# Cross attention: the queries of two heads side by side in one bank, their second copy made by transfers within SBUF

### Which function is being tuned?

```python
def _mha(x, y, wq, wk, wv, li1_w, li1_b, ...):
    xn = _ln(x, lnx_g, lnx_b)
    yn = _ln(y, lny_g, lny_b)
    q = jnp.einsum('bsc,hcd->bhsd', xn, wq)
    k = jnp.einsum('btc,hcd->bhtd', yn, wk)
    v = jnp.einsum('btc,hcd->bhtd', yn, wv)
    a = jax.nn.softmax(jnp.einsum('bhsd,bhtd->bhst', q, k) * D ** (-0.5), axis=-1)
    o = jnp.einsum('bhst,bhtd->bhsd', a, v)
    o = o.transpose(0, 2, 1, 3).reshape(x.shape[0], x.shape[1], H * D)
    x_out = x + o @ li1_w + li1_b
    ...
return x + _mha(x, ee, a2_wq, a2_wk, a2_wv, ..., causal=False)
```

### What does the change do?

The queries of two batch rows come in two items ("both") in place of four. An item has four pairs of heads; each head of a pair has 64 columns of weights and goes to 64 rows of the bank, one head to the lower rows and the next to the upper ones. ScalarE and VectorE write the high and the low part of each half of the bank, and eight transfers from SBUF to SBUF copy every head's query to the other 64 partitions; TensorE waits for them before it takes the next batch row's maxima. The items stand behind the sums of tiles 4 and 6 of every even batch row, "turn" always stands ahead of the last tile's sums, and the "rest" items stand behind the sums of tiles 4 and 8. The loops over passes are written out on all engines.

```diff
+        both = [("both", k) for k in range(2)]
+        heads = lambda t, slot, r, k: t[CY * r:CY * r + CY, slot:slot + 2, :].rearrange("p b (q r s) -> p q b r s", r=2, s=S)[:, 4 * k:4 * k + 4, :, r, :]
         score = []
         for q in range(2):
-            score += [("long", k) for k in range(4 * q, 4 * q + 4)] + [("short", 4 * q), ("short", 4 * q + 2), ("rest", q)]
+            score += [("long", k) for k in range(4 * q, 4 * q + 4)] + [("short", 4 * q), ("short", 4 * q + 2)]
+        rest = [("rest", q) for q in range(2)]
...
-        first = turn + query + score[:6] + [("turn2", 0), ("turn2", 1)] + score[6:] + rows
+        first = turn + query + score[:6] + rest[:1] + [("turn2", 0), ("turn2", 1)] + rest[1:] + score[6:] + rows
...
             if ahead1:
-                for j, (m, late) in enumerate(((1, 0), (1, 0), (1, 1), (1, 0), (2, 0), (1, 0), (1, 0), (1, 0), (1, 0), (1, 0), (2, 0))):
-                    n = sum(len(t) for t in before + behind)
-                    before[j] += score[n:n + m]
-                    behind[j] += score[n + m:n + m + late]
-                assert sum(len(t) for t in before + behind) == len(score)
+                for j in range(2):
+                    before[j].append(score[j])
+                before[2].append(score[2])
+                behind[2].append(score[3])
+                for j in range(3, 11):
+                    before[j].append(score[j + 1])
+                behind[4] += rest[:1]
+                behind[8] += rest[1:]
                 before[11] += rows
             if ahead2:
+                before[12] += turn
                 if i % 2 == 0:
-                    behind[10] += turn + query[:1]
-                    before[12] += query[1:3]
-                    behind[12] += query[3:]
-                else:
-                    before[12] += turn
+                    behind[4] += both[:1]
+                    behind[6] += both[1:]
             return list(zip(before, behind))
...
         ITEMS = sum(slots(item) for i in range(HB) for step in schedule(i, False) for item in step[0] + step[1])
-        QUERIES, FIRST = 4 * (HB // 2), sum(slots(item) for item in first)
+        QUERIES, FIRST = 2 * 2 * (HB // 2), sum(slots(item) for item in first)
...
                         if not (last and i >= HB - 2):
                             context.load(sp, g * HB + (i + 2), slot_of(i + 2))
+                            if i % 2 == 0:
+                                sp.wait_ge(queries_ready, g * (HB // 2) + (i // 2 + 1))
+                                for t in (q_hi, q_lo):
+                                    for r in range(2):
+                                        v = lambda rows: t[CY * rows:CY * rows + CY, slot_of(i + 2):slot_of(i + 2) + 2, :].rearrange("p b (q r s) -> p b q r s", r=2, s=S)[:, :, :, r, :]
+                                        for b in range(2):
+                                            sp.dma_start(v(1 - r)[:, b, :, :], v(r)[:, b, :, :]).then_inc(queries_in, 16)
                         if not (last and i == HB - 1):
                             place_max(g * HB + (i + 1), slot_of(i + 1))
 
-                with sp.Fori(0, PASSES - 1) as g:
+                for g in range(0, PASSES - 1):
...
+                    elif kind == "both":
+
+                        for r in range(2):
+                            dve.wait_ge(hi_done, ring.queries + 1)
+                            ring.queries += 1
+                            last = nc.vector.tensor_tensor(heads(q_lo, slot, r, item[1]), bank[CY * r:CY * r + CY, :].rearrange("p (q b s) -> p q b s", q=4, b=2),
+                                                           heads(q_hi, slot, r, item[1]), ALU.subtract)
+                            if r == 0:
+                                last.then_inc(half_done, 1)
...
+                    if kind == "both" and item[1] == 1:
+                        dve.wait_ge(half_done, ring.queries // 2 - 2)
+                        dve.wait_ge(ring_done, ring.base + (n + 1))
+                        dve.sem_inc(queries_ready, 1)
...
+                def high_both(n, base, k, slot):
+
+                    act.wait_ge(ring_filled, base + (n + 1))
+                    for r in range(2):
+                        act.copy(heads(q_hi, slot, r, k), ps[CY * r:CY * r + CY, RING + n % 3, :].rearrange("p (q b s) -> p q b s", q=4, b=2)).then_inc(hi_done, 1)
...
-                                if item[0] == "query":
-                                    high(n, ring.base, item[1], slot_of(i + 2))
+                                if item[0] == "both":
+                                    high_both(n, ring.base, item[1], slot_of(i + 2))
...
+                    elif kind == "both":
+                        for q in range(4):
+                            for r in range(2):
+                                last = nc.tensor.matmul(bank[CY * r:CY * r + CY, P * q:P * q + P], w["query_fold"][:, 8 * item[1] + 2 * q + r, 0, :],
+                                                        w["xqT"][:, bass.ds(x * S, 2 * S)], start=True, stop=True)
...
                         for j, (early, late) in enumerate(schedule(i, last)):
                             scores(x, i, j)
+                            if i % 2 == 1 and j == 0 and early:
+                                pe.wait_ge(queries_in, (g * (HB // 2) + (i + 1) // 2) * 128)
                             for item in early:
                                 put_ahead(ring, item, x, i)
                             for k in SUMS_AFTER.get(j, ()):
...
-                with pe.Fori(0, PASSES - 1) as g:
+                for g in range(0, PASSES - 1):
                     one_pass(g, False)
```

More of the change, by code:

```diff
@@ L940, in cross_attention @@
         ring_filled, ring_done, hi_done = sem("ring_filled"), sem("ring_done"), sem("hi_done")
+        half_done = sem("half_done")
+        queries_ready, queries_in = sem("queries_ready"), sem("queries_in")
         max_ready, rows_ready, rows_in = sem("max_ready"), sem("rows_ready"), sem("rows_in")
@@ L1072, in _ @@
                 one_pass(0, False)
-                with pool.Fori(1, PASSES - 1) as g:
+                for g in range(1, PASSES - 1):
                     one_pass(g, False)
@@ L1143, in one_pass @@
                                     take(ring, item, x + 1, slot_of(i + 1))
-                                elif item[0] in ("turn", "query"):
+                                elif item[0] in ("turn", "both"):
                                     take(ring, item, x + 2, slot_of(i + 2))
@@ L1180, in _ @@
                 one_pass(0, False)
-                with dve.Fori(1, PASSES - 1) as g:
+                for g in range(1, PASSES - 1):
                     one_pass(g, False)
@@ L1229, in one_pass @@
                                 n = ring.take(item)
-                                if item[0] == "query":
-                                    high(n, ring.base, item[1], slot_of(i + 2))
+                                if item[0] == "both":
+                                    high_both(n, ring.base, item[1], slot_of(i + 2))
                         sums_out(x)
-                with act.Fori(0, 2) as g:
+                for g in range(0, 2):
                     one_pass(g, False)
                 act.wait_ge(ternary, 3)
-                with act.Fori(2, PASSES - 1) as g:
+                for g in range(2, PASSES - 1):
                     one_pass(g, False)
@@ L1296, in put_ahead @@
                 def put_ahead(ring, item, x, i):
-                    n = 2 if item[0] in ("turn", "query") else 1
+                    n = 2 if item[0] in ("turn", "both") else 1
                     put(ring, item, x + n, slot_of(i + n))
```

### Where does the old version spend its time?

One profiled execution on the slowest core, in us unless ns is written; L12 is line 12 of the kernel. 1 busy time (PEld: TensorE's weight loads), 2 busy tenths in 40 slices (PEclk: granted clock), 3 DMA queues, 4 the chain that ended last, 5 costly groups with the idle time before them and its releaser, 6 DMA issues. The chain is left out here.

```text
span 1764.7 us, 28555 instructions
## 1 busy us (share of the span) xinstructions
PE 1523.0 (86%) x10425; PEld 727.8 (41%) x10425; DVE 1124.2 (64%) x2190; ACT 706.0 (40%) x842; POOL 522.9 (30%) x419
## 2 busy tenths in 40 slices
PE   4687864598999999999999999999999768788887
PEld 3355543233333333333334334343343425464645
DVE  7767885588566666665665666656663274848473
ACT  1444541144444444444444444444444203232323
POOL 5211224235334243342342432423420030303030
PEclk9898987699999999999999999999999998999999
DMA  7000000200000000000000000000000000000000
GB/s 117 1 1 1 0 1 19 63 11 10 20 11 10 20 11 11 20 11 20 11 10 20 11 11 20 11 17 13 13 10 3 14 0 1 1 12 0 12 0 12
DMA packets 36089, 24.66 MB, mean 14 GB/s; under 512 B 19208, under 2 KB 31120, under 8 KB 35984
## 3 DMA queue, kind: packets, MB, share of 16 engines
q1 hardware_dynamic: 34096, 23.09, 5.3%
q10 hardware_dynamic: 1888, 0.01, 0.1%
HBM read 21.65 MB, written 1.05 MB: 13 GB/s over the span
## 5 line engine op out<-in xcount | busy, mean ns | idle before, releaser
L1223 ACT ACTIVATE cross_expd<-banks 128x1024 f32<-128x1024 f32 x384 | 392.0, 1024 | 384.2 <-PE banks L1310 372.3
L1327 PE MATMUL banks<-cross_expd,keys 128*64 128x512 f32 (+1 forms) x1664 | 399.5, 604 | 5.3 <-PE banks L1259 4.0
L1310 PE MATMUL banks<-cross_q_hi,cross_ctx_T 64*128 64x512 f16 x1536 | 295.5, 381 | 12.2 <-issue 7.8
L1310 PE MATMUL banks<-cross_q_lo,cross_ctx_T 64*128 64x512 f16 x1536 | 293.6, 379 | 0.0
L1101 DVE TENSOR_REDUCE cross_part_max<-banks 128x1 f32<-128x512 f32 x256 | 175.4, 685 | 143.8 <-PE banks L1273 143.3
L882 POOL TENSOR_TENSOR keys<-keys,context_mean 128x832 f32<-128x832 f32 x32 | 51.8, 1617 | 543.4 <-DVE context_mean L910 525.1
L1102 DVE TENSOR_REDUCE cross_part_max<-banks 128x1 f32<-128x512 f32 x256 | 173.9, 679 | 0.0
L1327 PEld LDWEIGHTS banks<-cross_expd,keys 128*64 128x64 f32 (+1 forms) x1664 | 102.9, 136 | 165.2 <-issue 123.3
L1273 PE MATMUL banks<-cross_ctx_T,cross_q_hi 64*128 64x512 f16 (+1 forms) x1024 | 151.6, 334 | 14.8 <-DVE cross_part_max L1101 9.2
L1310 PEld LDWEIGHTS banks<-cross_q_hi,cross_ctx_T 64*128 64x128 f16 x1536 | 75.1, 94 | 184.6 <-issue 118.4
L1106 DVE TENSOR_REDUCE cross_part_max<-banks 128x2 f32<-128x512 f32 x128 | 87.5, 684 | 51.1 <-PE banks L1273 50.7
(11 more groups left out here) (246 smaller groups left out, 2166.9 us busy)
## 6 DMA issues: line engine op xcount, KB each, us to landing
keys<-in_ctx SPq DMA_DIRECT2D x32, 384.0 KB
prep_x<-in_x SPq DMA_DIRECT2D x4, 256.0 KB, 4.6
li_a<-in_L_xattn_a_li_w SPq DMA_DIRECT2D x4, 256.0 KB, 4.4
attended<-in_L_ffn_expert_w SPq DMA_DIRECT2D x1, 1024.0 KB, 7.8
cross_q_hi<-cross_max_rows SPq DMA_DIRECT2D x64, 2.0 KB
fin_x<-in_x SPq DMA_DIRECT2D x4, 256.0 KB, 2.9
out_x<-fin_acc SPq DMA_DIRECT2D x4, 256.0 KB, 2.3
keys<-in_ctx SPq DMA_DIRECT2D x32, 16.2 KB
```

The source lines that it names most:

```text
L1223: act.activation(expd[:, e:e + 2, 512 * (j % 2):512 * (j % 2) + 512], two, ACT.Exp, scale=SCORE_SCALE / QUERY_SCALE).then_inc(exp_done, 1)
L1310: last = nc.tensor.matmul(ps[:, SCORE + 2 * k + r, :], ctx_T[rows, slot_of(i), at:at + P], q[rows, slot_of(i), 512 * half:512 * half + 512 ...
L1327: last = nc.tensor.matmul(ps[CY * half:CY * half + CY, SUM, :], ctx_n[0:m, slot_of(i), j, :], expd[0:m, k, 512 * half:512 * half + 512], s ...
```

### How long did it take before?

| what | value |
|---|---|
| time, median of 3 runs | 1760.57 us (1760.33 to 1763.68) |
| profiled execution: its own time | 1766.6 us |
| profiled execution: span | 1764.7 us |
| TensorE matmul busy (share of the span) | 1523.0 us (86%) |
| VectorE, ScalarE, GpSimd busy | 1124.2, 706.0, 522.9 us |
| mean granted clock of TensorE | 0.954 |
| a steady pass, 626 to 752 us: TensorE, VectorE, ScalarE, GpSimd busy | 121.08, 78.55, 57.70, 41.04 of 126 us |
| granted clock in that pass, share of time that the DMA engines were busy | 0.99, 0.05 |

### What happened to the run time?

Slower: a run takes 0.56% more time than it did.

The kernel after takes 1772.09 us (median of 5 runs, 1771.47 to 1777.49) against 1760.91 us of the kernel before, run beside it. The ratio is 1.0056, with a 95% interval of 1.0032 to 1.0079: slower by 0.6%. The profiled execution of after has a span of 1770.3 us (before: 1764.7), a mean granted clock of 0.939 (before: 0.954), and TensorE busy for 1507.5 us (before: 1523.0). TensorE has less to do, and yet the end comes later. In the cross attention itself, from its first score product to the end of ScalarE's last copy, the two traces take the same time, 1029.0 us before and 1029.5 after: what the change takes away there comes back as something else. The 6 us by which this span is longer lie in the stage behind it, 391.0 and 397.2 us.

A forecast was written before the change was run, and what follows sets the result against it. TensorE was taken to set the pace in the cross attention, busy 121.08 of 126 us in a steady pass. 1760.6 - 33 (query products) - 12 (waits) + 5 (transfers and maxima) gave about 1721 us, range 1703 to 1754.

The forecast's parts named there:

- The queries' products: Cross attention, TensorE: a pair of heads costs what one head cost, halving 69.9 us; about 33 us go.
- The waits that go: Cross attention, TensorE: 12 us taken of 26 us of waits at the remainders (12.5), loop ends (7.8) and queries (5.5).
- The transfers: Eight per pair of batch rows, 512 KB in 128-byte pieces: estimated 10.7 us, against 14.5 us left in six tiles.
- The 5 us charged for waits: Cross attention: charge in all for barely timely transfers and the row maxima queueing behind them.
- VectorE and ScalarE keep their number of operations: Cross attention: the change leaves these two engines' operation count as it was; no time charged for it.
- VectorE's low parts only as a delay of the transfers: Cross attention: VectorE finishes the low parts in some 3 us, after which the transfers take 10.7 us.
- The strongest way to a slower kernel: Transfers take 18 us, TensorE waits 6.5 us at each of 15 pairs, 97 us; near 1813 us. Slower: chance 0.16.

### Why was the prediction wrong?

The forecast was 1721 us, faster by 2%, in a range of 1703 to 1754; the kernel took 1772.09 us, and its direction was wrong too.

**The main cause.** In the cross attention a new wait of TensorE, and the half clock behind it, used up all that the change had saved there (1029.0 us before, 1029.5 after). A bank with queries is given back only after ScalarE (1.18 us) and VectorE (1.41 us) have gone through both of its halves, twice what the whole bank took before (0.58 and 0.69). In the kernel after this bank is filled behind the sums of tiles 4 and 6, right ahead of the next products for the maxima, and on VectorE the variances (1.2 us) stand between the low parts and those maxima. The ring has three banks and those products need two, so TensorE stands 2.13 us at the first item of a pair and 0.97 us at the second, 46.5 us for the fifteen pairs and 54.4 with the smaller waits of this kind, and after the long wait its clock falls to half for 3.4 us at twelve pairs. With the variances alone moved one tile later the kernel took 1722.89 us, some 50 us less than with them in place; with the items ahead of the sums as well it took 1699.58 us.

How the 50 us divide can be read off. The waits shrink by 23.6 us (54.4 to 30.8). The clock's part shows within the kernel after, where one even batch row with the same waits (3.1 us) kept its full clock and the next but one did not. These are ScalarE's copies at the ends of batch rows, in the timeline:

```profile
476.06 0.58 ACT L1235 COPY attended<-banks 128x512 f32<-128x512 f32 x1 [2.65 <-PE banks L1364]
510.11 0.58 ACT L1235 COPY attended<-banks 128x512 f32<-128x512 f32 x1 [2.65 <-PE banks L1364]
539.30 0.58 ACT L1235 COPY attended<-banks 128x512 f32<-128x512 f32 x1 [2.65 <-PE banks L1364]
575.04 0.58 ACT L1235 COPY attended<-banks 128x512 f32<-128x512 f32 x1 [2.65 <-PE banks L1364]
```

The two even batch rows last 34.05 and 35.74 us (510.11 - 476.06, 575.04 - 539.30); the 1.69 us between them are the price of one stretch at half clock, and twelve of them are 20 us. The finishing stage behind the cross attention, whose code is the same, is 6 us shorter too (397.2 to 391.1 us). Together this is 50 us, as measured.

**The queries' products: right.** It was forecast that two heads in 64 columns each cost TensorE what one head cost in 128, so that 33 of 69.9 us go. With the items ahead of the sums the new products are busy 32.8 us for fifteen pairs, and one pair in the old form adds 5.2: 38.0 us in place of 69.9, 32 us less. The Trainium skill, "TensorE: Matmul & The Clock Gate", section "Part 3: Packing small matmuls — row/col tiling", says that several matmuls placed in separate tiles of the array run at the same time; the trace agrees, 0.14 us per head (32.8 us for 240) in place of 0.27 (69.9 for 256).

**The waits that go: too small.** The forecast took 12 us off the 26 of TensorE's waits at the remainders, the loop ends and the queries. With the remainders moved and the passes written out, but the old queries, the kernel was 24 us faster (1766.65 to 1742.48 us). All three waits all but went; moving the remainders gained little, as 12.1 us of waits came at the products behind them, while 17.3 us at the loop ends and behind the turned context (one wait more than was counted) fell to 0.8.

**The transfers: near the size, and not the risk.** The estimate was 10.7 us from the first issue to the last landing. In the trace of after the eight transfers of one pair are issued from 626.79 to 632.99, and 2.3 us to land makes 8.5 us. The batch row's last copy starts at 639.96, so they are in time, and no wait of TensorE for them is in the trace. The 5 us charged for waits were none: with the transfers for one pair in fifteen only, the kernel took 1775.13 us, 1.0058 of before, against 1.0056 with all of them.

**The step that failed.** "VectorE and ScalarE keep their number of operations" was true (64 each) and was taken to mean that they cost nothing. The forecast followed VectorE's low parts only as a delay of the transfers, some 3 us, and did not ask which bank they hold in that time and what stands next in VectorE's order. That term was missing: +46.5 us of waits at the query items and +20 us of clock. With -32 us for the products, -24 for the rest of the change and +6 in the finishing stage this comes to +17 us, against +11 measured. The strongest way to a slower kernel that was named, slow transfers, was not the one that came.

**What stays open.** In the profiled executions the kernel after is slower, and not level, by its finishing stage behind the cross attention. It was 397.2 us in the kernel after and 399.1 with the transfers once, the two kernels with half clock in the steady passes, and 391 to 393 us in the others and before. Its windows show a lower granted clock where it is longer (0.92 and 0.94; after first, then the kernel with the variances later):

```profile
1373.00:1770.00 397.00, 319.60 (x1812) 201.58 (x1812) 225.35 (x536) 107.61 (x147) 79.93 (x51) 0.92 0.02 6
```

```profile
1329.30:1720.40 391.10, 313.15 (x1812) 195.57 (x1812) 225.67 (x536) 107.66 (x147) 79.93 (x51) 0.94 0.02 6
```

Why the clock is lower there was not tried. Nor was it found why the pairs before those twelve keep their full clock with the same wait.

### What carries over to other kernels?

In a ring of a few banks, follow an item that moves from TensorE's fill to the last engine that gives the bank back, in that engine's own order: here 1.18 us of ScalarE, 1.41 us of VectorE and 1.2 us of an unrelated reduction used up a saving of 32 us in the products and more in other waits. A bank read in two halves of 64 partitions, each with its own instruction, comes back in twice the time. Put an item with a long way back ahead of TensorE work that needs no bank of the ring (the sums of two tiles, 1.9 us), not behind it. Where TensorE is the busy engine, price a new wait at more than its length: a wait of 2.13 us here cost another 1.69 us at half clock, at twelve of fifteen pairs.

### What did the runs show of the hardware?

A wait of TensorE of 2.13 us was followed by 3.4 us at half clock in the middle of a stage that is otherwise at full clock, at twelve pairs of batch rows and not at the three before them. The two waits of 0.87 and 0.98 us in the kernel with the variances later, 6 us apart, were not.

ScalarE's copy and VectorE's subtraction of 512 columns took as long on 64 partitions (580 and 688 ns) as on 128 (583 and 692 ns).

The eight transfers of 64 KB within SBUF, in pieces of 128 bytes, doubled the DMA's share in the steady passes (0.05 to 0.10) and left the length of the kernel as it was.
